# Two pre-normalised graph layers over 32 batches: one scratch write left out, and the order of four engines' work recut around it

## The chip, the cores and the metric

The kernel runs on one core of one Trainium2 chip. The metric is the time of one execution on the device in microseconds (us). A core has TensorE (matmuls, PE in the profile, its weight loads PEld), VectorE (DVE), ScalarE (ACT), GpSimd (POOL) and SyncE (SP), which issues all DMA transfers here. They run side by side and wait for one another through semaphores, which the kernel names and counts by hand.

## What is computed

`x` holds 32 batches of 256 rows (graph nodes) by 512 columns (features). Each layer normalises the rows, applies relu and adds its result to `x`.

```
h = relu(layernorm(x))
# first layer: attention over the 512 columns
q = wq . h;  k = wk . h                      # 512 values each, per batch
att[m, n] = softmax_n(leaky(q[n] + k[m]))    # slope 0.01
x = x + relu(adj @ (h @ att.T) + bm)
h = relu(layernorm(x))
# second layer: two kernels over the 256 rows
z_l = h @ W_lang.T;  z_g = h @ W_grav.T;  v = h @ W_V.T
A_l = relu(cosine(z_l, z_l)) * not_eye;  A_g = exp(-dist2(z_g, z_g) / (2 sigma^2)) * not_eye
K = w * rowstochastic(A_l * adj) + (1 - w) * rowstochastic(A_g * adj)
x = x + (K @ v) @ W_O.T
```

## The kernel before, in words

All of the work is in float32 accuracy: each operand of a matmul is split into a high part (rounded to the fast float32r type, copied by ScalarE) and a low part (the rest, subtracted by VectorE), and `product` (line 339) adds three matmuls: high by high, high by low, low by high. So nearly each result of TensorE passes through ScalarE (`..._hi`) and VectorE (`..._lo`) before TensorE can use it.

The loop goes over batches in *turns*. In turn b TensorE does the second layer of batch b, the weighted sum of the first layer for batch c = b + 1, the product with adj for batch a = b + 2, and the mixing for e = b - 1; ScalarE also normalises batch d = b + 3. The order of each engine's work is written out by hand in `first_turn`, `turn` and `last_turn`, one set for each engine (TensorE from line 556, ScalarE from 840, GpSimd from 958, VectorE from 1304); SyncE's is at line 310. An engine stops at its first wait that isn't met, and all behind it on that engine stands.

TensorE's order in a turn (lines 542 to 604): the projections of h2 on ul (30 matmuls, 256 columns), then on ug (9, and after another wait 21), the weighted sum (24, 512 columns), the product with adj (24, 258 columns), the Gram matrices (24), half of V (12), transposes of K (4), of the Gram rows (8) and of h2 (8), the mixing (12), the other half of V (12): 188 in all. The projections on ug use the PSUM banks in which V of the batch before stands, so they wait for the low part of V: `pe.wait_ge(s.v_lo_done, ...)`, once for each half. The projection on ul waits for `h2t_lo`.

The softmax of the first layer has a form that needs no matrix of exponentials: att is the larger of two outer products, built from exp of q and of k. VectorE builds the weights `pw` (`weights_p`, line 1067) from a row `r_row` and columns `a_col`, `b_col`; it builds the sums (`sum_p`, line 1053) from rows `a_row`, `b_row` and the column `r_col`. These need q and k both as columns (as TensorE leaves them, `qk`, 128 partitions of 2 x 4 values) and as rows on all partitions (`qk_rows`). The way from one to the other is through DRAM: `write_qk` writes `qk` to `qk_scratch`, and `read_qk` (line 262) reads it back to all partitions. The softmax also needs the maximum of q over the 512 columns: VectorE reduces `qk` to one value a partition (`top_q`, line 1024), `write_qk` writes these 128 values too (`q_top`, 4 bytes each) in a second DMA on the same semaphore, and `max_of_q` (line 1028) takes the maximum over the 128 values that have come back at the end of `qk_rows`. `rows_of` (line 1046) waits for `qk_rows` and does maximum, `clamp_row`, `bias_of_exps` and `clamp_col`; ScalarE's `exps`, `exp_row` and `exp_ab_rows` wait for its results, and in its order V's first high part (`high_v(b, 0)`) stands behind them.

```
def read_qk(c):
    sp.wait_ge(s.qk_out, 32 * c.n)
```

The names that the text uses: `gt_hi`, `gt_lo` and `qk` come from the product with adj (`high_gt`, `low_gt`); `t_hi`, `t_lo` ("T") from the projections; `h_hi`, `h_lo` are batch d's normalised input (`high_h`, `low_h`), used by the product with adj one turn later; `h2t_hi`, `h2t_lo` are the transposed input of the second layer; `rinv_col` is 1/sum of the softmax, which goes through DRAM as well; `copy_out` (ScalarE) copies a half of a batch's result out of PSUM for the store. In VectorE's order at the end of a turn stand the kernels' norms, `low_h2t(c)`, `rows_of(a)`, `low_h(d)`, `weights_p(a)`, `low_v(b, 0)` and half of `sum_p(a)`; at the start of the next one `low_v` of the other half.

## Time and profile before

| | us |
|---|---|
| median of 3 runs | 1207.98 (1206.6 to 1211.9) |
| the profiled execution, its own time | 1207.35 |
| its span, first to last instruction | 1205.6 |
| TensorE busy in it | 1102.7 (91%) |
| VectorE busy | 885.9 (73%) |
| ScalarE busy | 754.4 (63%) |
| mean granted clock of TensorE | 0.957 |

The profile is of one execution. Its times are counted from the first instruction. A turn n begins here with the first matmul of its projection on ul: turn 0 at 48.57 us, turn 1 at 83.52, turn 2 at 125.40, turn 18 at 704.77, turn 19 at 739.45, turn 30 at 1139.32, turn 31 (the last) at 1173.54. The granted clock is 1.00 at 2.4 GHz and 0.50 at 1.2 GHz. "Idle" of an engine is time without work; what the profile names behind the arrow is the work whose semaphore ended that idle time. In the tables a group of instructions is named by its output, an arrow and its inputs, buffer numbers left out; `banks` and `gram` are PSUM.

### The profile page before, as it was taken

To read this page: it belongs to the slowest core of one execution; us is meant where nothing else is said; L and a number is where in the kernel's file an instruction comes from. 1 tells how busy PE (TensorE), PEld (TensorE's weight loads), DVE (VectorE), ACT (ScalarE), POOL (GpSimd) and SP (SyncE) were. 2 spreads that over 40 slices of the span, in tenths; PEclk is the share of its full clock that TensorE was granted. 3 is DMA by queue.
4 is the path that set the end of the run, shared out by engine and by line. 5 is a ranking of instruction groups with operands and counts; after the bars stand their busy time and mean duration, and the time that the engine had idled before them with its cause. 6 is when DMAs were issued, how large, how long until landed. Compare 5 with 4: busy or idle time off the path is not lost. (4 is left out here: it accounts for less than half of the span.)

```text
span 1205.6 us, 17496 instructions
## 1 busy us (share of the span) xinstructions
PE 1102.7 (91%) x6175; PEld 963.0 (80%) x6175; DVE 885.9 (73%) x2418; ACT 754.4 (63%) x1400; POOL 73.3 (6%) x107
## 2 busy tenths in 40 slices
PE   9978989899989999989899898998988999989998
PEld 6967877787778887878788787887777788878886
DVE  6758877768877778877678777778876778776575
ACT  5546666656666657656666666666666566766463
POOL 0000000000000000000000000000000000000000
PEclk9998999999989999989999999999999998999999
DMA  6111321221331222321221232222331312331211
GB/s 227 38 29 19 73 72 38 64 65 53 73 73 34 68 64 54 73 72 34 68 64 54 73 73 32 70 65 54 73 73 29 74 49 68 73 73 30 55 36 53
DMA packets 60022, 74.21 MB, mean 62 GB/s; under 512 B 25120, under 2 KB 33568, under 8 KB 59936
## 3 DMA queue, kind: packets, MB, share of 16 engines
q1 hardware_dynamic: 59936, 73.10, 24.4%
q8 instruction: 49, 0.80, 0.4%
q14 instruction: 37, 0.30, 0.1%
HBM read 56.04 MB, written 17.05 MB: 61 GB/s over the span
## 5 line engine op out<-in xcount | busy, mean ns | idle before, releaser
L343 PE MATMUL banks<-h2t_hi,ug_hi 128*128 128x256 f32 x320 | 113.9, 356 | 90.3 <-DVE v_lo L978 90.1
L343 PEld LDWEIGHTS banks<-h2t_hi,ug_hi 128*128 128x128 f32 x320 | 77.4, 242 | 101.8 <-DVE v_lo L978 101.6
L1029 DVE TENSOR_REDUCE q_max<-qk_rows 128x1 f32<-128x128 f32 x31 | 8.9, 286 | 146.1 <-DMA qk_rows<-qk_scratch 146.1
L934 POOL TENSOR_TENSOR rstd<-var_eps,minus_half 128x2 f32<-128x2 f32 x64 | 49.2, 768 | 995.8 <-DVE var_eps L991 995.8
L344 PE MATMUL banks<-h2t_lo,ug_hi 128*128 128x256 f32 x320 | 106.7, 333 | 0.0
L345 PE MATMUL banks<-h2t_hi,ug_lo 128*128 128x256 f32 x320 | 106.0, 331 | 0.0
L675 ACT ACTIVATE h<-xt,shift,rstd 128x512 f32<-128x512 f32 x128 | 97.5, 810 | 5.7 <-DVE shift L1008 3.9
L368 PE MATMUL banks<-pw_hi,gt_hi 128*128 128x512 f32 x248 | 99.9, 403 | 1.2 <-DVE pw_lo L1076 1.1
L343 PE MATMUL banks<-m_hi,h2t_hi 128*128 128x512 f32 x256 | 100.7, 393 | 0.0
L345 PE MATMUL banks<-m_hi,h2t_lo 128*128 128x512 f32 x256 | 100.1, 391 | 0.0
L344 PE MATMUL banks<-m_lo,h2t_hi 128*128 128x512 f32 x256 | 99.8, 390 | 0.0
L343 PE MATMUL gram<-t_hi,h2t_hi 128*128 128x512 f32 x256 | 99.7, 389 | 0.0
L345 PE MATMUL gram<-t_hi,h2t_lo 128*128 128x512 f32 x256 | 99.6, 389 | 0.0
L344 PE MATMUL gram<-t_lo,h2t_hi 128*128 128x512 f32 x256 | 99.6, 389 | 0.0
L369 PE MATMUL banks<-pw_lo,gt_hi 128*128 128x512 f32 x248 | 99.6, 402 | 0.0
L370 PE MATMUL banks<-pw_hi,gt_lo 128*128 128x512 f32 x248 | 98.6, 397 | 0.0
L692 ACT ACTIVATE a_col<-qk,q_bias 128x4 f32<-128x4 f32 x32 | 9.5, 298 | 138.8 <-DVE q_bias L1033 138.8
L343 PE MATMUL banks<-h2t_hi,ul_hi 128*128 128x256 f32 x320 | 90.5, 283 | 0.3 <-DVE h2t_lo L1097 0.3
L344 PE MATMUL banks<-h2t_lo,ul_hi 128*128 128x256 f32 x320 | 90.5, 283 | 0.0
L345 PE MATMUL banks<-h2t_hi,ul_lo 128*128 128x256 f32 x320 | 90.4, 283 | 0.0
L730 ACT ACTIVATE yn<-h,bm_col 128x512 f32<-128x512 f32 x62 | 75.1, 1213 | 22.7 <-DVE h L1086 22.7
L1060 DVE SCALAR_TENSOR_TENSOR h<-stage_a,r_col 128x512 f32<-128x512 f32 x124 | 87.7, 747 | 0.0
(220 smaller groups left out, 3169.5 us busy)
## 6 DMA issues: line engine op xcount, KB each, us to landing
qk_rows<-qk_scratch SPq DMA_DIRECT2D x31, 576.0 KB, 4.8
xt<-in_x SPq DMA_DIRECT2D x32, 512.0 KB, 6.5
out_x<-result SPq DMA_DIRECT2D x31, 512.0 KB, 5.6
wcat<-rinv_scratch SPq DMA_DIRECT2D x31, 256.0 KB, 4.7
stage_b<-norm_scratch SPq DMA_DIRECT2D x31, 256.0 KB, 3.5
stage_a<-in_wl SPq DMA_DIRECT2D x4, 256.0 KB, 5.2
stage_b<-in_wg SPq DMA_DIRECT2D x1, 1024.0 KB, 8.5
yn<-in_wo_t SPq DMA_DIRECT2D x2, 256.0 KB, 8.5
```

The lines of the kernel that those rows point to most:

```text
L343: nc.tensor.matmul(dst, lh, rh, start=(starts and n == 0), stop=False, skip_group_check=onto)
L344: nc.tensor.matmul(dst, lh, rl, start=False, stop=False, skip_group_check=onto)
L345: last = nc.tensor.matmul(dst, ll, rh, start=False, stop=(ends and n == len(pairs) - 1), skip_group_check=onto)
L368: nc.tensor.matmul(dst, gt_hi[:, j, rs], pw_hi[:, j, :], start=(j == 0), stop=False)
L369: nc.tensor.matmul(dst, gt_hi[:, j, rs], pw_lo[:, j, :], start=False, stop=False)
L370: last = nc.tensor.matmul(dst, gt_lo[:, j, rs], pw_hi[:, j, :], start=False, stop=(j == FT - 1))
L675: nc.scalar.activation(done[0][:, r, :], src[:, r, :], ACT.Relu, bias=shift[:, which, r:r + 1], scale=rstd[:, which, r:r + 1]).then_inc(do ...
L692: nc.scalar.activation(dst[:, :], qk[:, 0, :], ACT.Exp, bias=q_bias[:, k:k + 1], scale=(1.0, SLOPE)[k]).then_inc(s.exps_done, 1)
L730: nc.scalar.activation(yn[:, r, :].rearrange("q (t p) -> q t p", t=FT), ys[:, r, :].rearrange("q (p t) -> q t p", t=FT), ACT.Relu, bias=bm ...
L934: nc.gpsimd.tensor_tensor(dst, src, minus_half[:, :], ALU.pow).then_inc(done, 1)
L1029: nc.vector.reduce_max(q_max[:, :], q_row, AX_X).then_inc(s.q_max_done, 1)
L1060: nc.vector.scalar_tensor_tensor(out=p_of_row[:, t % 2, :], in0=a_row, scalar=r_col[:, t:t + 1], in1=b_row, op0=ALU.mult, op1=ALU.max, acc ...
```

## The change

- `q_top` is no longer written for the batches after the first: `qk_scratch` and `qk_rows` lose its 128 values, `write_qk` its second DMA, `read_qk` waits for 16 instead of 32, and `max_of_q` takes the maximum over the 512 values of q's row.
- The copies of q and k out of PSUM leave `low_gt` and become `take_qk`, which stands ahead of both halves of `low_gt` and of `aggregate2`.
- In VectorE's turn `rows_of(a)` stands ahead of `low_h2t(c)`, and `low_h` moves to the next turn, behind `low_p`; in ScalarE's turn `high_h` moves to the next turn, behind `high_pw`, and `copy_out(e, 1)` from the start of the next turn to the end of this one.
- In the first turn VectorE does `rows_of(c)`, `weights_p(c)` and half of `sum_p(c)` ahead of T's low parts, and ScalarE the exponentials between T's high parts.
- In the last turn TensorE does 4 matmuls whose result nobody reads ahead of `transpose_last_k`, and 4 behind it (`spin`).

```diff
--- before.py
+++ after.py
@@ -110,7 +110,7 @@
         q_bias = sb("q_bias", [P, 2])
         a_col = sb("a_col", [P, FT])
         b_col = sb("b_col", [P, FT])
-        qk_rows = sb("qk_rows", [P, 2 * N + P])
+        qk_rows = sb("qk_rows", [P, 2 * N])
         r_row = sb("r_row", [P, N])
         r_col = sb("r_col", [P, FT])
         den_col = sb("den_col", [P, FT])
@@ -169,8 +169,8 @@
         END_KT_BANK, END_OUT_BANK = 2, [3, 2]
         Q_ROW_BANK, K_ROW_BANK = 4, 7
 
-        qk_scratch = nc.dram_tensor("qk_scratch", [1, 2 * N + P], f32)
-        q_part, k_part, top_part = slice(0, N), slice(N, 2 * N), slice(2 * N, 2 * N + P)
+        qk_scratch = nc.dram_tensor("qk_scratch", [1, 2 * N], f32)
+        q_part, k_part = slice(0, N), slice(N, 2 * N)
         rinv_scratch = nc.dram_tensor("rinv_scratch", [P, FT], f32)
         norm_scratch = nc.dram_tensor("norm_scratch", [P, 2 * RT], f32)
 
@@ -253,14 +253,11 @@
 
             def write_qk(c):
                 sp.wait_ge(s.qk_done, FT * (c.n + 1))
-                sp.dma_start(qk_scratch[0, 0:2 * N].rearrange("(s p j) -> p s j", p=P, j=FT), qk[:, :, :],
+                sp.dma_start(qk_scratch[0, :].rearrange("(s p j) -> p s j", p=P, j=FT), qk[:, :, :],
                              allow_slow_non_contiguous=True).then_inc(s.qk_out, 16)
-                sp.wait_ge(s.q_top_done, c.n + 1)
-                sp.dma_start(qk_scratch[0, top_part].rearrange("(p s) -> p s", s=1), q_top[:, :],
-                             allow_slow_non_contiguous=True).then_inc(s.qk_out, 16)
 
             def read_qk(c):
-                sp.wait_ge(s.qk_out, 32 * c.n)
+                sp.wait_ge(s.qk_out, 16 * c.n)
                 sp.dma_start(qk_rows[:, :], qk_scratch[0, :].partition_broadcast(P)).then_inc(s.qk_in, 16)
 
             def write_rinv(c):
@@ -463,11 +460,15 @@
                         [(kt_hi[:, m, rs], kt_lo[:, m, rs], v_hi[m][:, :], v_lo[m][:, :])
                          for m in range(RT)]).then_inc(s.out_done, 1)
 
+            def spin(dst, count):
+
+                for n in range(count):
+                    nc.tensor.matmul(bank[dst][:, :], m_lo[:, 0, 0:P], m_lo[:, 0, :], start=True, stop=True)
+
             def warm_up():
 
                 pe.wait_ge(s.warm_ready, 1)
-                for n in range(WARM_UPS):
-                    nc.tensor.matmul(bank[WARM_BANK][:, :], m_lo[:, 0, 0:P], m_lo[:, 0, :], start=True, stop=True)
+                spin(WARM_BANK, WARM_UPS)
 
             def part_of_u(u, stage, d, k):
                 last = nc.tensor.matmul(bank[U_BANK[u][d]][:, d * P:N], stage[:, k, d * P:(d + 1) * P],
@@ -656,7 +657,11 @@
                 mix_at_end(e, 0)
                 mix_at_end(e, 1)
                 values(b, 1)
+                pe.wait_ge(s.al_done, b.n + 1)
+                pe.wait_ge(s.dist_done, b.n + 1)
+                spin(LAST_OUT_BANK[0], 4)
                 transpose_last_k(b)
+                spin(LAST_OUT_BANK[0], 4)
                 pe.wait_ge(s.v_lo_done, RT * B)
                 mix_last(b, 0)
                 mix_last(b, 1)
@@ -839,16 +844,16 @@
 
             def first_turn():
                 b, c, a, d = FIRST, batch(1), batch(2), batch(3)
+                exps(c)
                 high_tl(b, 0)
+                exp_row(c)
                 high_tl(b, 1)
+                exp_ab_rows(c, qk_rows[:, q_part])
                 high_tg(b, 0)
-                exp_row(c)
+                high_pw(c, 0, 2)
                 high_tg(b, 1)
-                exps(c)
-                high_pw(c, 0, 2)
+                high_pw(c, 2, FT)
                 high_v(b, 0)
-                high_pw(c, 2, FT)
-                exp_ab_rows(c, qk_rows[:, q_part])
                 normalised(a, xt[a.x], (h, s.h_done), 0, s.shift1)
                 high_h(a)
                 copy_s(b, 0)
@@ -859,7 +864,6 @@
                 normalised(c, xt[c.x], (h2, s.h2_done), 1, s.shift2)
                 high_h2t(c)
                 normalised(d, xt[d.x], (h, s.h_done), 0, s.shift1)
-                high_h(d)
                 high_v(b, 1)
                 exps(a)
                 exp_row(a)
@@ -869,8 +873,9 @@
                 c, a, d, e = after(b, 1), after(b, 2), after(b, 3), after(b, -1)
                 if b.n > 1:
                     high_v(e, 1)
-                    copy_out(after(e, -1), 1)
                 high_pw(c, 0, FT)
+                if adj:
+                    high_h(a)
                 high_tl(b, 0)
                 sort_norms(e)
                 high_tl(b, 1)
@@ -890,7 +895,6 @@
                 high_h2t(c)
                 if norm0:
                     normalised(d, xt[d.x], (h, s.h_done), 0, s.shift1)
-                    high_h(d)
                 if adj:
                     exps(a)
                     exp_row(a)
@@ -898,10 +902,10 @@
                 act.wait_ge(s.out_done, RT * b.n)
                 high_v(b, 0)
                 copy_out(e, 0)
+                copy_out(e, 1)
 
             def last_turn(b, e):
                 high_v(e, 1)
-                copy_out(after(e, -1), 1)
                 sort_norms(e)
                 high_tl(b, 0)
                 high_tl(b, 1)
@@ -1012,12 +1016,16 @@
                 dve.wait_ge(s.h_hi_done, RT * (a.n + 1))
                 nc.vector.tensor_tensor(h_lo[:, :, :], h[:, :, :], f(h_hi[:, :, :]), ALU.subtract).then_inc(s.h_lo_done, RT)
 
+            def take_qk(c, pairs):
+                for i, pair in enumerate(pairs):
+                    j = 2 * i
+                    dve.wait_ge(s.gt_hi_done, FT * c.n + j + 2)
+                    nc.vector.tensor_copy(qk[:, :, j:j + 2].rearrange("q s j -> q j s"),
+                                          pair[:, :, C:CQ]).then_inc(s.qk_done, 2)
+
             def low_gt(c, pairs, first=0):
                 for i, pair in enumerate(pairs):
                     j = 2 * (first + i)
-                    dve.wait_ge(s.gt_hi_done, FT * c.n + j + 2)
-                    nc.vector.tensor_copy(qk[:, :, j:j + 2].rearrange("q s j -> q j s"),
-                                          pair[:, :, C:CQ]).then_inc(s.qk_done, 2)
                     nc.vector.tensor_tensor(gt_lo[:, j:j + 2, 0:C], pair[:, :, 0:C], f(gt_hi[:, j:j + 2, 0:C]),
                                             ALU.subtract).then_inc(s.gt_lo_done, 2)
 
@@ -1045,7 +1053,7 @@
 
             def rows_of(c):
                 dve.wait_ge(s.qk_in, 16 * c.n)
-                max_of_q(c, qk_rows[:, top_part])
+                max_of_q(c, qk_rows[:, q_part])
                 clamp_row(c, qk_rows[:, k_part])
                 bias_of_exps(c)
                 clamp_col(c)
@@ -1213,6 +1221,7 @@
             low_h(FIRST)
             statistics1(batch(1))
             aggregate1(batch(1))
+            take_qk(FIRST, FIRST_GT_PAIRS)
             low_gt(FIRST, FIRST_GT_PAIRS)
             top_q(FIRST)
             dve.wait_ge(s.tri_done, 3)
@@ -1247,10 +1256,10 @@
             residual(FIRST, 0)
             residual(FIRST, 1)
             statistics2(FIRST)
+            take_qk(batch(1), GT1_PAIRS)
             low_gt(batch(1), GT1_PAIRS[0:1])
             aggregate2(FIRST)
             low_gt(batch(1), GT1_PAIRS[1:2], 1)
-            top_q(batch(1))
             mask_u(1, 2)
             mask_u(1, 3)
             minus_mean_rstd(FIRST, 1, s.rstd2, s.shift2)
@@ -1303,15 +1312,16 @@
 
             def first_turn():
                 b, c, a, d = FIRST, batch(1), batch(2), batch(3)
+                rows_of(c)
+                weights_p(c, 0, FT)
                 low_t(b, 0, s.tl_hi_done, banks23, s.tl_lo_done)
-                rows_of(c)
+                sum_p(c, 0, 2)
                 minus_mean_rstd(a, 0, s.rstd1, s.shift1)
                 low_t(b, 1, s.tg_hi_done, banks01, s.tg_lo_done)
-                weights_p(c, 0, FT)
+                sum_p(c, 2, FT)
                 low_p(c, 0, 2)
+                low_p(c, 2, FT)
                 low_v(b, 0)
-                low_p(c, 2, FT)
-                sum_p(c, 0, FT)
                 low_h(a)
                 dve.wait_ge(s.rinv_in, 16 * c.n)
                 scale_y(c, 0)
@@ -1319,9 +1329,9 @@
                 residual(c, 0)
                 residual(c, 1)
                 statistics2(c)
+                take_qk(a, GT_PAIRS)
                 aggregate2(c)
                 low_gt(a, GT_PAIRS)
-                top_q(a)
                 minus_mean_rstd(c, 1, s.rstd2, s.shift2)
                 statistics1(d)
                 aggregate1(d)
@@ -1329,7 +1339,6 @@
                 minus_mean_rstd(d, 0, s.rstd1, s.shift1)
                 low_h2t(c)
                 rows_of(a)
-                low_h(d)
                 low_v(b, 1)
                 weights_p(a, 0, FT)
                 sum_p(a, 0, 2)
@@ -1341,6 +1350,8 @@
                 sum_p(c, 2, FT)
                 low_p(c, 0, 2)
                 low_p(c, 2, FT)
+                if adj:
+                    low_h(a)
                 low_t(b, 0, s.tl_hi_done, banks23, s.tl_lo_done)
                 low_t(b, 1, s.tg_hi_done, banks01, s.tg_lo_done)
                 kernels(e)
@@ -1355,13 +1366,12 @@
                 residual(c, 1)
                 statistics2(c)
                 if adj:
+                    take_qk(a, GT_PAIRS)
                     low_gt(a, GT_PAIRS[0:1])
                 aggregate2(c)
                 combine(e)
                 if adj:
                     low_gt(a, GT_PAIRS[1:2], 1)
-                if adj:
-                    top_q(a)
                 minus_mean_rstd(c, 1, s.rstd2, s.shift2)
                 if norm0:
                     statistics1(d)
@@ -1370,11 +1380,9 @@
                 norms_of(b)
                 if norm0:
                     minus_mean_rstd(d, 0, s.rstd1, s.shift1)
-                low_h2t(c)
                 if adj:
                     rows_of(a)
-                if norm0:
-                    low_h(d)
+                low_h2t(c)
                 if adj:
                     weights_p(a, 0, FT)
                 low_v(b, 0)
```

## Rows read from the trace of the kernel before

**Rows 1.** The page's first part: busy time, share of the span, instructions of each engine
```profile
PE 1102.7 (91%) x6175; PEld 963.0 (80%) x6175; DVE 885.9 (73%) x2418; ACT 754.4 (63%) x1400; POOL 73.3 (6%) x107
```
**Rows 2.** The waits: engine and line, released by: us in total, times, longest us
```profile
DVE q_max L1029 <- DMA qk_rows<-qk_scratch: 146.1, 30, 7.4
...
PE banks L343 <- DVE v_lo L978: 90.1, 51, 5.2
```
**Rows 3.** Busy time by stretch: turns 2 to 29, then turns 18, 0, 1, 30
```profile
core 0: us, PE busy (x) PEld busy (x) DVE busy (x) ACT busy (x) POOL busy (x), PEclk, DMA share, GB/s
125.40:1139.32 1013.92, 932.40 (x5266) 820.08 (x5265) 760.36 (x2066) 651.03 (x1200) 61.93 (x83) 0.96 0.25 60
704.77:739.45 34.68, 32.27 (x190) 28.14 (x188) 27.18 (x74) 23.22 (x43) 2.24 (x3) 1.00 0.25 52
48.57:83.52 34.95, 30.46 (x173) 26.22 (x172) 24.12 (x61) 19.13 (x35) 3.32 (x5) 0.95 0.09 23
83.52:125.40 41.88, 35.62 (x188) 31.24 (x189) 26.48 (x73) 22.80 (x42) 2.24 (x3) 0.88 0.21 42
1139.32:1173.54 34.22, 30.58 (x165) 26.47 (x164) 23.82 (x63) 20.85 (x37) 1.55 (x2) 0.95 0.21 52
```
**Rows 4.** Timeline of TensorE, turn 19: start, us, operation, [idle before, releaser]
```profile
746.14 0.39 PE L343 MATMUL banks<-h2t_hi,ug_hi 128*128 128x256 f32 x1 [2.94 <-DVE v_lo L978]
...
748.08 0.58 PE L343 MATMUL banks<-h2t_hi,ug_hi 128*128 128x256 f32 x1 [0.61 <-DVE v_lo L978]
```
**Rows 5.** Timeline of VectorE, end of turn 18 and start of turn 19
```profile
726.71 0.17 DVE L1019 COPY qk<-banks 128x4 f32<-128x4 f32 x1
...
734.84 1.23 DVE L1097 TENSOR_TENSOR h2t_lo<-banks,h2t_hi 128x1024 fp32r<-128x1024 f32 x1
741.27 0.28 DVE L1029 TENSOR_REDUCE q_max<-qk_rows 128x1 f32<-128x128 f32 x1 [5.21 <-DMA qk_rows<-qk_scratch]
...
742.25 1.22 DVE L1013 TENSOR_TENSOR h_lo<-h,h_hi 128x1024 fp32r<-128x1024 f32 x1
743.57 1.92 DVE L1071 TENSOR_SCALAR pw<-r_row,a_col,b_col 128x512 f32<-128x512 f32 x4
...
747.34 0.69 DVE L978 TENSOR_TENSOR v_lo<-banks,v_hi 128x512 fp32r<-128x512 f32 x1
...
749.50 1.21 DVE L1076 TENSOR_TENSOR pw_lo<-pw,pw_hi 128x1024 fp32r<-128x1024 f32 x1
```
**Rows 6.** Timeline of ScalarE, end of turn 18 and start of turn 19
```profile
724.60 1.17 ACT L687 CAST gt_hi<-banks 128x256 fp32r<-128x256 f32 x4
...
742.24 0.30 ACT L692 ACTIVATE a_col<-qk,q_bias 128x4 f32<-128x4 f32 x1 [4.89 <-DVE q_bias L1033]
...
744.66 0.57 ACT L736 CAST v_hi<-banks 128x512 fp32r<-128x512 f32 x1
```
**Rows 7.** Timeline of SyncE's queue, turn 18: start and length of the issue
```profile
728.72 0.36 SPq L256 DMA_DIRECT2D qk_scratch<-qk  x1
...
736.35 0.33 SPq L264 DMA_DIRECT2D qk_rows<-qk_scratch  x1
```
**Rows 8.** DMA issues: engine, operation, count, KB each, median us from issue to landing
```profile
qk_rows<-qk_scratch SPq DMA_DIRECT2D x31, 576.0 KB, 4.8
...
qk_scratch<-qk SPq DMA_DIRECT2D x31, 4.0 KB, 2.2
qk_scratch<-q_top SPq DMA_DIRECT2D x31, 0.5 KB, 7.2
rinv_scratch<-rinv_col SPq DMA_DIRECT2D x31, 2.0 KB, 1.4
```
**Rows 9.** Timeline of VectorE, turn 18: the maximum over four values
```profile
729.20 0.15 DVE L1026 TENSOR_REDUCE q_top<-qk 128x1 f32<-128x4 f32 x1
```
**Rows 10.** Timeline of VectorE and TensorE, turn 0
```profile
53.20 1.23 DVE L1286 TENSOR_TENSOR t_lo<-banks,t_hi 128x1024 fp32r<-128x1024 f32 x1 [1.44 <-POOL adj_off L955]
...
56.65 1.22 DVE L1286 TENSOR_TENSOR t_lo<-banks,t_hi 128x1024 fp32r<-128x1024 f32 x1 [1.17 <-ACT t_hi L736]
...
79.48 0.45 PE L401 MATMUL banks<-ident,h 128*128 128x128 f32 x1 [3.09 <-ACT h L675]
```

## The prediction

> **What bounds the kernel now.** The page comes first: TensorE is busy for 91% of the span [rows 1], so a change pays only where it takes away TensorE's idle time or its slow clock. The waits say where that is: 90.1 us of TensorE's idle time is spent ahead of the projection on ug, in waits for the low part of V, up to 5.2 us at a time, and VectorE itself waits 146.1 us for `qk_rows`, up to 7.4 us at a time [rows 2]. The stretches give the floor. Turns 2 to 29 last 1013.92 us, with TensorE busy for 932.40 at a mean granted clock of 0.96. Turn 18 had the full clock (2.4 GHz) throughout: 34.68 us, of which TensorE was busy for 32.27 [rows 3]. So a turn with neither idle time nor a slow clock takes 32.27 us, against a mean of 1013.92 / 28 = 36.21. Of the 3.94 us between them, (1013.92 - 932.40) / 28 = 2.91 is idle time and the other 1.03 the halved clock that follows it.
>
> What holds V's low part back is read in turns 18 and 19 (from 704.77 and from 739.45). TensorE has finished with ul 3.75 us after the turn began (746.14 - 2.94 - 739.45) and stands for 2.94 us, then 0.61 more for the second half of V [rows 4]. VectorE had been idle for 5.21 us before 741.27, until `qk_rows` landed; from there it goes without a pause through the row maximum, `r_row`, `h_lo`, `pw` and the sums to the second `v_lo`, which ends at 748.03, 6.76 us later [rows 5]. ScalarE has waited 4.89 us for the same rows before it can copy V [rows 6]. SyncE issued the writing of q and k at 728.72 and its reading back only at 736.35 [rows 7]. That is 7.63 us, and the issues view says who took it: the write of `qk` lands in 2.2 us, the 0.5 KB of `q_top` behind it takes 7.2 [rows 8].
>
> **The change, part by part.**
>
> *q_top goes.* Its reduction (0.15 us, [rows 9]) and its write are removed, and the reading then waits for the first write alone: 2.2 us instead of 7.6, so 5.4 earlier. The maximum is now taken over 512 values rather than 128. By the 4 values in 0.15 us [rows 9] and 128 in 0.28 [rows 5], a value costs about 1.1 ns, so 512 take 0.71: +0.43 us on VectorE. The bounds are 0 and 0.6. The reading moves 512 KB instead of 576; I keep its 4.8 us.
>
> *q and k copied ahead.* Now the write goes out at 728.72, behind the second copy; the first copy starts at 726.71 [rows 5] and both can stand there, since all four gt_hi copies ended by 725.77 [rows 6]. The second one (0.1 us) now lies ahead of the low parts, the statistics' closing and POOL's power; TensorE's next need of them is behind it by microseconds. The write goes at about 726.95, 1.8 us earlier. With the frame of a turn at full speed (turn 18's own less its 2.41 us of idle time, 34.68 - 32.27), the write goes at 726.95 - 704.77 - 2.41 = 19.8, lands at 22.0, and the rows are in at 26.9. VectorE reaches them at 734.84 - 704.77 - 2.41 = 27.7, where `h2t_lo` stood [rows 5]. So its wait of 4 to 5 us goes, with 0.8 to spare.
>
> *The rows ahead of h2t_lo, h_lo moved to the next turn.* `h2t_lo` (1.23 us) takes the very place of `h_lo` (1.22 us) in the chain of rows 5, so the chain to the second `v_lo` keeps its 6.76 us, plus the 0.43: 27.7 + 7.2 = 34.9, or 2.6 us into the next turn. TensorE asks for it at 3.75 + 1.33 = 5.1 (746.14 to 747.47, [rows 4]): 2.5 to spare. `h2t_lo` itself ends at 27.7 + 0.98 + 0.43 + 1.23 = 30.3, and the next ul projection asks for it at 32.3: 2.0 to spare. Its price, should the rows be late: whatever they are late by over 2 us stops TensorE at the start of the turn. The `pw_lo` pair starts 2.16 us behind the start of the second `v_lo` (749.50 - 747.34, [rows 5]), thus at 4.1, and the first is there at 5.3; the weighted sum starts at 3.75 times 2 = 7.5. On ScalarE `h_hi` (two copies) and on VectorE `h_lo` now stand before T's parts: 4.1 + 2 x 1.21 + 1.22 + 2 x 1.22 = 10.2 us for the last `t_lo`. TensorE asks for it behind 24 products of the weighted sum, at 0.17 us each even by the turn's mean (32.27 / 188 products), so after 11.6. All cost nothing, by 1.4 us at the least.
>
> *copy_out(e, 1) a turn earlier* puts one copy (about 0.5 us) ahead of V's second high part: ScalarE does exps to V in 2.4 us [rows 6], starts at 29.1, ends both output copies by about 32.8 and V's second half by 33.7, before VectorE wants it at 34.2. On SyncE's queue the norms' write is no longer stuck behind the rows' reading; POOL's three powers keep their order.
>
> So in turns 2 to 29 no wait is left: 28 x 32.27 = 903.6, which is **110.3 us less**. Turn 30 loses its idle 3.64 us and about 0.05 x 34.2 = 1.7 of clock [rows 3]: **5.3 less**.
>
> *Turn 0.* VectorE starts it at 53.20, released by POOL's adj_off [rows 10]. The rows take 1.4 us to 54.6; ScalarE, now waiting there with its exps first, does three small ones, a T copy and exp_row (0.7) by 56.4; `pw` 1.92, `t_lo` 1.22, two sums 1.3 (what is left in rows 5 between `pw` and the second `v_lo` beside the first), `t_lo` 1.22: the second `t_lo` ends at 62.1 instead of 57.87 [rows 10]. TensorE wants it at about 58.5, so it stands for 3.6 us, and again for some 1.6 until V's low part. About 5.3 us are lost there. But the turn has 3.09 us of idle time before h2's transposes [rows 10] and 4.49 in all [rows 3]; what comes then starts about 1 us later than now (y's sums come first, so 1/sum goes out 1.7 us earlier). With a stretch of halved clock behind the new gap I take **+1.0**, bounds -0.5 and +4.
>
> *Turn 1* held the longest wait for V's low part, 5.2 us [rows 2], 6.3 of idle time in all, and ran at a mean clock of 0.88 [rows 3]. Its rows now come 7 us earlier. With pw's low parts 1.1 us late it takes 32.3 + 1.1 = 33.4 instead of 41.88: **8.5 less**, bounds 5 and 9.6.
>
> *Start and end.* The first copies wait for all four gt_hi copies: +0.3, bounds 0 and 0.7. The 8 products of spin stand in two waits of the last turn, for K and its low part; at 0.17 to 0.25 us each they cost 2 at the most were there no cover, and I take +0.1. No trace shows what they would save; the clock of the last turn was full enough that I take nothing.
>
> **Sum**: -110.3 - 5.3 + 1.0 - 8.5 + 0.3 + 0.1 = -122.7, against the profiled execution's 1207.35 us: 1084.6. The median of the runs is 0.6 higher, 1207.98, so about 1085.
>
> **What the skill says against it.** `qk` is still written in 256 pieces of 16 bytes, as small as `rinv_col`'s, which land in 1.4 us [rows 8]. The Trainium skill (DMA: Bandwidth & Descriptors, the table at its head and "Anatomy of one DMA") says that below 512 B the engine does read-modify-write, and that completion waits for the write receipt, longest in HBM. By that rule the 7.2 us might belong to all the small pieces and stay. The two writes share a semaphore, so the profile's split of 2.2 and 7.2 is an inference; `rinv_col` speaks against the rule, the 4-byte pieces of `q_top` would be its worst case.
>
> **The rivals.**
> - *The small pieces of qk carry the 7.9 us.* Then the rows land at 19.8 + 7.9 + 4.8 = 32.5, `h2t_lo` at 35.1: TensorE stands 2.9 us at each turn's start, about as long as now, with 0 to 1 us of clock: 35.2 to 36.1 a turn, 1165 to 1191. For it: the shared semaphore. Against: rows 8 on `rinv_col`. Chance 0.07.
> - *A shorter wait stays*, on `h2t_lo`, V or `pw_lo`, because landings scatter or a chain is 2 to 3 us longer than I sum: 0.5 to 1.5 us a turn, so 1099 to 1127, more with clock. For it: spare times of only 1.4 to 2.5 us. Chance 0.17.
> - *Slower.* `h2t_lo` now queues behind the wait for `qk_rows`. Each us by which the rows come after 29.7 delays the ul projection itself, 28 us over the kernel. It decides at 29.7 + 3.94 = 33.6, 6.7 us later than I have it; at 34 it gives about 1220. It needs a write slower than today's with less to write; rows 7 and 8 speak against. Chance 0.03.
> - *No change*: TensorE's stop only moves, to T's parts behind `h_lo` or to K, at the same length. VectorE is busy 27.18 of 34.68 us [rows 3], so there is room. Chance 0.04.
>
> **The numbers.** The forecast has 0.69, with its own range from 1079 (turn 0 and 1 at their best bounds) to 1093. To hold 0.8 the range takes in the nearer half of the shorter wait: 1079 to 1108. A difference of 0.5%, 6 us, is about what a measurement of this kernel can tell from none. Faster: 0.69 + 0.17 + 0.07 = 0.93; same 0.04; slower 0.03.
>
> **What would show it.** Right: in turns 2 to 29 no TensorE wait for `v_lo` over 0.3 us, granted clock 1.00, 32.3 us a turn; the write of `qk` landing in 2.2 us and VectorE's wait for `qk_rows` near 0; a maximum of 0.7 us; a gap of 3 to 4 us in turn 0 at 58. Wrong: the write landing in 6 us or more, a wait of TensorE for `h2t_lo` at a turn's start, or another wait of the same size.

## The result, and the profile after

| | before | after |
|---|---|---|
| median of 8 runs each, in us, on the same chip | 1209.65 (1206.6 to 1211.9) | 1061.9 (1061.72 to 1062.93) |
| ratio after / before, with its 95% interval | | 0.8781 [0.877, 0.8792] |
| the profiled execution's own time | 1207.35 | 1061.91 |
| its span | 1205.6 | 1060.2 |
| mean granted clock of TensorE | 0.957 | 0.998 |

The kernel is faster by 12.2%. The forecast was 1085 us with a range down to 1079: the direction and the mechanism are right, the gain is 23 us larger than was summed, and the time lies outside the range.

The first part of the page of after, to be read beside [rows 1], with its row for the granted clock over 40 slices (each digit is a slice of 26.5 us, in tenths of full speed): TensorE is now busy nearly all the time, and no slice shows a halved clock. A stretch of 3.41 us of it in turn 0 is too short to be seen there.

```profile
PE 1048.2 (99%) x6183; PEld 922.5 (87%) x6183; DVE 891.2 (84%) x2387; ACT 752.8 (71%) x1400; POOL 73.4 (7%) x107
...
PEclk9999999999999999999999999999999999999999
```

The stretches of after: turns 2 to 29, turn 18 alone, then turns 0, 1 and 30. They answer to [rows 3], in the same columns.

```profile
116.46:999.40 882.94, 882.94 (x5266) 783.23 (x5265) 764.79 (x2040) 651.08 (x1204) 61.97 (x83) 1.00 0.24 67
621.00:652.53 31.53, 31.53 (x190) 27.97 (x188) 27.37 (x75) 23.29 (x44) 2.24 (x3) 1.00 0.25 69
48.82:83.47 34.65, 30.50 (x173) 26.13 (x172) 24.71 (x61) 18.80 (x35) 3.36 (x5) 0.95 0.10 23
83.47:116.46 32.99, 31.86 (x188) 28.11 (x189) 29.88 (x81) 24.90 (x48) 2.24 (x3) 1.00 0.18 39
999.40:1028.10 28.70, 28.70 (x165) 25.10 (x164) 20.65 (x55) 17.86 (x30) 1.55 (x2) 1.00 0.17 39
```

In turns 2 to 29 the first two numbers are equal: in 882.94 us TensorE has no idle time, and its granted clock is 1.00. A turn takes 882.94 / 28 = 31.53 us. That is less than the 32.27 that turn 18 of before was *busy* [rows 3], with the same 188 products, and it is the riddle of this result: a floor read from the busy time was not the floor.

SyncE's queue in turn 18 of after: start and length of the issue. Its turn began at 621.00.

```profile
639.51 0.36 SPq L256 DMA_DIRECT2D qk_scratch<-qk  x1
641.08 0.33 SPq L261 DMA_DIRECT2D qk_rows<-qk_scratch  x1
648.15 0.33 SPq L274 DMA_DIRECT2D norm_scratch<-norms  x1
```

The reading goes 1.57 us behind the writing, where it was 7.63 [rows 7]. The DMA issues of after answer to [rows 8]: KB each, median us from issue to landing.

```profile
qk_rows<-qk_scratch SPq DMA_DIRECT2D x31, 512.0 KB, 4.0
...
qk_scratch<-qk SPq DMA_DIRECT2D x31, 4.0 KB, 2.1
rinv_scratch<-rinv_col SPq DMA_DIRECT2D x31, 2.0 KB, 1.4
```

The timeline of VectorE, end of turn 18 and start of turn 19 of after (turn 19 begins at 652.53), to be read beside [rows 5]:

```profile
639.22 0.27 DVE L1023 COPY qk<-banks 128x4 f32<-128x4 f32 x2
...
647.76 0.68 DVE L1037 TENSOR_REDUCE q_max<-qk_rows 128x1 f32<-128x512 f32 x1
...
649.14 1.22 DVE L1105 TENSOR_TENSOR h2t_lo<-banks,h2t_hi 128x1024 fp32r<-128x1024 f32 x1
650.62 1.91 DVE L1079 TENSOR_SCALAR pw<-r_row,a_col,b_col 128x512 f32<-128x512 f32 x4 [0.26 <-ACT r_row L707]
652.45 0.68 DVE L982 TENSOR_TENSOR v_lo<-banks,v_hi 128x512 fp32r<-128x512 f32 x1
...
654.39 0.69 DVE L982 TENSOR_TENSOR v_lo<-banks,v_hi 128x512 fp32r<-128x512 f32 x1
...
656.54 2.35 DVE L1084 TENSOR_TENSOR pw_lo<-pw,pw_hi 128x1024 fp32r<-128x1024 f32 x2
658.80 1.22 DVE L1017 TENSOR_TENSOR h_lo<-h,h_hi 128x1024 fp32r<-128x1024 f32 x1
```

The maximum has no bracket: VectorE comes to it with no wait, since the rows landed 4.0 us behind their issue at 641.08, at 645.1. The only wait left in this chain is `pw` for ScalarE, 0.26 us. The second `v_lo` ends at 655.08, 2.55 us into the turn, and TensorE asks for it at 4.7 (30 products of ul and 9 of ug at 0.12 us each, start to start).

What is left of waits is in turns 0 and 1. TensorE's timeline of after there, only the rows with a wait; they answer to [rows 10]:

```profile
62.32 0.61 PE L340 MATMUL gram<-t_hi,h2t_hi 128*128 128x512 f32 x1 [3.40 <-DVE t_lo L1295]
...
83.47 0.35 PE L340 MATMUL banks<-h2t_hi,ul_hi 128*128 128x256 f32 x1 [0.75 <-DVE h2t_lo L1105]
...
92.02 0.47 PE L365 MATMUL banks<-pw_hi,gt_hi 128*128 128x512 f32 x1 [1.13 <-DVE pw_lo L1084]
```

The gap in turn 0 is the one that was forecast (3.6 us until 62.1; measured 3.40 until 62.32), and so is `pw_lo` being late in turn 1 (1.1; measured 1.13). The second stop that was forecast for turn 0, some 1.6 us ahead of V's low part, isn't there: behind the gap TensorE runs at half clock and comes to V later.

### The profile page after: what moved, and what is told of

It is laid out like the page before. It is cut to its first block, busy times and chain, and to the rows that moved or that the text cites. A ratio compares the mean times of both kernels' runs of the same rounds, so it can differ in the third digit from the quotient of the medians.

```text
span 1060.2 us, 17452 instructions
## 1 busy us (share of the span) xinstructions
PE 1048.2 (99%) x6183; PEld 922.5 (87%) x6183; DVE 891.2 (84%) x2387; ACT 752.8 (71%) x1400; POOL 73.4 (7%) x107
## 4 chain that ended last, share of the span: by engine, by line
PE 96%; DVE 2%; ACT 1%; DMA 0%; issue 0%; POOL 0%; SPq 0%; DVEq 0%; ACTq 0%
PE banks L342 18%; PE banks L340 18%; PE banks L341 18%; PE gram L340 6%; PE gram L341 6%; PE gram L342 6%; PE banks L366 6%; PE banks L365 5%; PE banks L367 5%; PE gram L427 3%; PE banks L398 3%; PE banks L446 1%; PE banks L474 1%; DMA wcat<-in_adj_wq_wk 0%; DVE pw L1079 0%
## 5 line engine op out<-in xcount | busy, mean ns | idle before, releaser
L365 PE MATMUL banks<-pw_hi,gt_hi 128*128 128x512 f32 x248 | 97.4, 393 | 1.1 <-DVE pw_lo L1084 1.1
L741 ACT COPY stage_a<-gram 128x512 f32<-128x512 f32 x64 | 37.7, 590 | 76.7 <-PE gram L342 76.4
L340 PE MATMUL banks<-h2t_hi,ug_hi 128*128 128x256 f32 x320 | 90.6, 283 | 0.0
L341 PE MATMUL banks<-h2t_lo,ug_hi 128*128 128x256 f32 x320 | 90.6, 283 | 0.0
L342 PE MATMUL banks<-h2t_hi,ug_lo 128*128 128x256 f32 x320 | 90.5, 283 | 0.0
L741 ACT CAST t_hi<-banks 128x512 fp32r<-128x512 f32 x128 | 72.5, 597 | 19.9 <-PE banks L342 19.9
L987 DVE BATCH_NORM_STATS2 stats<-xt 128x6 f32<-128x512 f32 x128 | 81.9, 682 | 4.0 <-DMA xt<-in_x 4.0
```

Source lines behind the costliest of these rows:

```text
L340: nc.tensor.matmul(dst, lh, rh, start=(starts and n == 0), stop=False, skip_group_check=onto)
L341: nc.tensor.matmul(dst, lh, rl, start=False, stop=False, skip_group_check=onto)
L342: last = nc.tensor.matmul(dst, ll, rh, start=False, stop=(ends and n == len(pairs) - 1), skip_group_check=onto)
L365: nc.tensor.matmul(dst, gt_hi[:, j, rs], pw_hi[:, j, :], start=(j == 0), stop=False)
L741: nc.scalar.copy(dst, src).then_inc(done, 1)
L987: nc.vector.bn_stats(stats[:, which, r, :], src[:, r, :]).then_inc(stat_sem, 1)
```

## The experiments

All ratios are to the kernel before, on the same chip in the same session; before took between 1208 and 1242 us from one session to another, so times are compared by ratio or with their neighbours in that session. The kernels are named by their labels.

**e1_no_top_alone**: the kernel before with nothing but `q_top` left out.

```diff
-        qk_rows = sb("qk_rows", [P, 2 * N + P])
+        qk_rows = sb("qk_rows", [P, 2 * N])
...
-                sp.wait_ge(s.q_top_done, c.n + 1)
-                sp.dma_start(qk_scratch[0, top_part].rearrange("(p s) -> p s", s=1), q_top[:, :],
-                             allow_slow_non_contiguous=True).then_inc(s.qk_out, 16)
...
-                sp.wait_ge(s.qk_out, 32 * c.n)
+                sp.wait_ge(s.qk_out, 16 * c.n)
...
-                max_of_q(c, qk_rows[:, top_part])
+                max_of_q(c, qk_rows[:, q_part])
...
-                top_q(a)
```

> The kernel before with one part of the change alone: q_top's reduction and its write are left out for the batches after the first, the reading waits for the write of qk alone, and the maximum is taken over 512 values; every order stays as before. Theory (the late rows are the whole stop, and the 4-byte write is the whole lateness): the write of qk lands in about 2.2 us, the rows are in before VectorE asks for them, the second v_lo ends some 3.7 us into the turn against TensorE's need at 4.7, so turns 2 to 29 take 31.5 us each as in the changed kernel, and the kernel 1062 to 1067 us. Rival (the copying ahead and the reordering carry part of it): a wait of 0.5 to 2 us a turn stays, 1077 to 1120 us. Rival (the 16-byte pieces of qk are slow too): no write lands under 6 us, 1165 us or more.

Measured: 1064.64 us (before 1231.57), ratio 0.8659 [0.8632, 0.8686]. Its turns 2 to 29:

```profile
118.35:1001.28 882.93, 882.93 (x5266) 783.24 (x5264) 767.15 (x2038) 650.96 (x1201) 61.77 (x83) 1.00 0.24 67
```

The same 31.53 us a turn, and no idle time, with the maximum starting at 28.06 in the turn and `h2t_lo` and `h_lo` where they stood. So leaving out the one write of 0.5 KB, with its reduction, gives practically the whole gain. What remains to the changed kernel lies in turns 0 and 1, which together take 69.1 us here and 67.6 in after.

**e2_top_back**: the changed kernel with `q_top`, its write and the maximum over 128 values put back, the copies, the order and all else as changed.

```diff
-                sp.wait_ge(s.qk_out, 16 * c.n)
+                sp.wait_ge(s.qk_out, 32 * c.n)
...
                 if adj:
                     take_qk(a, GT_PAIRS)
+                    top_q(a)
                     low_gt(a, GT_PAIRS[0:1])
```

> The changed kernel with q_top written and read as before. Theory: the rows land 7.9 + 4.8 us behind the copies, 31.3 us into the turn instead of 24.1; h2t_lo now stands behind them and ends at 34.0, so TensorE stops for about 2.4 us ahead of the projection on ul and not ahead of ug; 34.0 us a turn at the full clock, 1135 us, and up to 1185 with halved clock behind the stops. Rival (the new order alone is worth the gain): 1062 to 1070 us.

Measured: 1201.18 us (before 1231.57), ratio 0.9763 [0.9736, 0.9791], slower than expected: 36.1 us a turn on average. Its waits (engine, line and what it waited for: us in total, times, longest):

```profile
DVE q_max L1040 <- DMA qk_rows<-qk_scratch: 171.3, 30, 8.2
...
PE banks L343 <- DVE h2t_lo L1108: 92.4, 30, 5.7
```

and its DMA issues:

```profile
qk_scratch<-qk SPq DMA_DIRECT2D x31, 4.0 KB, 2.3
qk_scratch<-q_top SPq DMA_DIRECT2D x31, 0.5 KB, 7.7
```

TensorE's stop has moved from V's low part to `h2t_lo` at the start of the turn, as the prediction's rivals said that it would if the rows stayed late. Why the stop is as long as before, though the copies stand earlier in the order: in two turns read, the write is issued 20.3 us into the turn instead of 18.5. The copies of q and k start 20.0 us into it, where after has 18.2 (both counted from the first product of ul). TensorE now starts its turn when `h2t_lo` is ready, and VectorE, whose work follows `h2t_lo`, has lost the lead on TensorE that it has in after; so the copies, and the rows behind them, come later again. This is read from the two traces and was not tried by itself. That feedback was not in my expectation.

**e3_copies_back**: the changed kernel with the copies of q and k back in `low_gt`.

```diff
                     j = 2 * (first + i)
+                    if c.n:
+                        dve.wait_ge(s.gt_hi_done, FT * c.n + j + 2)
+                        nc.vector.tensor_copy(qk[:, :, j:j + 2].rearrange("q s j -> q j s"),
+                                              pair[:, :, C:CQ]).then_inc(s.qk_done, 2)
...
-                    take_qk(a, GT_PAIRS)
                     low_gt(a, GT_PAIRS[0:1])
```

> The changed kernel with the copies of q and k back inside low_gt, the second one behind combine. The write goes out 1.7 us later (20.2 us into the turn instead of 18.5) and the rows land at about 25.8 instead of 24.1, still before VectorE asks for them at 26.8. Theory (the copying ahead is worth nothing once q_top is gone): turns stay at 31.53 us, the kernel 1062 us, within 1. Rival: a wait of VectorE for the rows in some turns, 1065 us or more.

Measured: 1062.52 us (before 1208.43), ratio 0.8796 [0.8777, 0.8816]; 31.53 us in turns 2 to 29, turn 1 0.8 us longer. VectorE did wait for the rows, five times, 2.8 us in all and 0.9 at the most; in turns 2 to 29 that cost TensorE nothing.

**e4_order_back**: the changed kernel with `low_h2t` ahead of `rows_of`, and `high_h` and `low_h` back in the turn before.

```diff
-                if adj:
-                    high_h(a)
...
+                low_h2t(c)
                 if adj:
                     rows_of(a)
-                low_h2t(c)
+                if norm0:
+                    low_h(d)
...
-                if adj:
-                    low_h(a)
```

> The changed kernel with low_h2t ahead of rows_of, and high_h and low_h at the end of the turn before, as they stood. The second v_lo ends 1.2 us later, 3.8 us into the turn, against TensorE's need at 4.7. Theory (0.9 us are left, so the order is worth nothing in the steady turns): 31.53 us a turn, 1062 to 1063 us. Rival: a stop at v_lo, 1065 us or more.

Measured: 1062.26 us, ratio 0.8792 [0.8774, 0.881]; turns of 31.53, turn 1 0.4 us longer. Neither e3 nor e4 can be told from after. With `q_top` gone the rows are early enough in either order.

**e5_first_turn_back**: turn 0 of ScalarE and VectorE in the order of before, all else as changed.

```diff
-                rows_of(c)
-                weights_p(c, 0, FT)
                 low_t(b, 0, s.tl_hi_done, banks23, s.tl_lo_done)
-                sum_p(c, 0, 2)
+                rows_of(c)
                 minus_mean_rstd(a, 0, s.rstd1, s.shift1)
                 low_t(b, 1, s.tg_hi_done, banks01, s.tg_lo_done)
-                sum_p(c, 2, FT)
+                weights_p(c, 0, FT)
...
```

> The changed kernel with the orders of VectorE and ScalarE in the first turn as before. The stop of 3.4 us at 62 with its stretch of halved clock goes, and the one of about 3 us ahead of h2's transposes comes back, as the kernel with q_top alone left out has it (turns 0 and 1 took 69.1 us there against 67.65). Theory (the new order of the first turn is a small gain, the stop only moves): 1063 to 1064 us. Rival (my prediction's term, a loss of 1.0 in turn 0): 1061 us.

Measured: 1062.78 us, ratio 0.8639 [0.8618, 0.8659]. Turn 0 took 35.45 us in its profile, with stops of 0.33, 1.29 and 3.09, the last ahead of h2's transposes as in [rows 10].

**e6_no_spin**: the changed kernel without the 8 products of `spin` and their two waits.

```diff
-                pe.wait_ge(s.al_done, b.n + 1)
-                pe.wait_ge(s.dist_done, b.n + 1)
-                spin(LAST_OUT_BANK[0], 4)
                 transpose_last_k(b)
-                spin(LAST_OUT_BANK[0], 4)
```

> The changed kernel without the 8 matmuls that nobody reads in the last turn. The last turn took 32.09 us with them and 32.06 without in the kernel before. Theory (they fill waits that stay as long): 1061.9 us, within 0.2. Rival (they keep the clock up for the last products): 1 us or more slower.

Measured: 1062.08 us, ratio 0.8634 [0.8613, 0.8654]; the last turn took 32.09 us with them and without them, and 32.06 in before.

**e9_changed_again**: the changed kernel itself, beside e5 and e6.

> The changed kernel as it is, timed once more beside the next three on one chip, since they differ from it by a few us at the most. 1062 us, within 0.5.

Measured: 1062.48 us (before 1231.22), ratio 0.8635 [0.8614, 0.8657]. So e5 and e6 are not distinguishable from the change, within 0.4 us of median. The profiled execution of e9 had the same stop of 3.4 us in turn 0, but the clock was halved for 6.83 us, from 61.4 to 68.2, where the first profile of after had 3.41, and turn 0 took 35.8 us instead of 34.65. In the profiles of e3 and e4, with the same order at this place and the same stop of 3.39 us, the clock stayed at 1.00: there TensorE stopped 1.34 and 1.32 us more for V's low part, and turn 0 took 34.64. So 3.41 us of halved clock made turn 0 no longer: they took the place of that second stop. One profile of turn 0 is uncertain by about 1 us.

**e12_first_turn_mixed**: an attempt at better than both: the rows first, but T's first low part ahead of the weights, and on ScalarE three of T's high parts ahead of the exponentials.

```diff
                 rows_of(c)
-                weights_p(c, 0, FT)
                 low_t(b, 0, s.tl_hi_done, banks23, s.tl_lo_done)
-                sum_p(c, 0, 2)
-                minus_mean_rstd(a, 0, s.rstd1, s.shift1)
+                weights_p(c, 0, FT)
                 low_t(b, 1, s.tg_hi_done, banks01, s.tg_lo_done)
+                minus_mean_rstd(a, 0, s.rstd1, s.shift1)
+                sum_p(c, 0, 2)
...
```

> The changed kernel with a third order in the first turn: ScalarE copies the three T parts that are ready before it waits for the exponentials' bias, and VectorE does the rows, the first T part, pw, the second T part, then all sums. Theory (the price of the new first turn is that T's parts wait for the exponentials): TensorE stands 0.6 us at 59 instead of 3.4 at 62, then about 3 us for V's low part, 1/sum goes out 1.8 us earlier, and turns 0 and 1 get 1.5 to 3.5 us shorter: 1058.5 to 1060.5 us. Rival (the waits only swap places): 1062 us, within 0.5.

Measured: 1062.0 us, median of 5 from 1060.15 to 1062.5, ratio 0.863 [0.8609, 0.8651]. The profiled execution was the fastest of the five: turn 0 in 33.04 us, no halved clock there, but a stop of 2.75 for V's low part. Its median is not apart from that of the change and lies above the 1058.5 to 1060.5 that was expected: nothing is shown for it.

**e7_one_stop** and **e8_two_stops** ask why the floor, the shortest time that TensorE's own work lets a turn take, was 0.74 us too high. If the busy time shown in a turn with stops contains some of each stop, then a changed kernel into which I put stops again must show more than 31.53 us of "busy" a turn, at full clock. In e7 the second `v_lo` is moved behind `pw_lo`; in e8 both are moved, the first between the two `pw_lo`.

```diff
-                if b.n > 1:
-                    low_v(e, 1)
                 sum_p(c, 2, FT)
                 low_p(c, 0, 2)
                 low_p(c, 2, FT)
+                if b.n > 1:
+                    low_v(e, 1)
```

```diff
-                if b.n > 1:
-                    low_v(e, 1)
                 sum_p(c, 2, FT)
                 low_p(c, 0, 2)
+                if b.n > 1:
+                    low_v(e, 0)
                 low_p(c, 2, FT)
+                if b.n > 1:
+                    low_v(e, 1)
...
-                low_v(b, 0)
```

> The changed kernel with one stop of TensorE a turn made on purpose: VectorE does low_v(e, 1) behind both low_p instead of ahead of sum_p, so the second part of the projection on ug has to wait until about 6.4 us instead of starting at 4.7. Theory (a stop costs more than the idle time that the profile shows, since the last matmul's end is drawn late and the first ones behind the stop start slower): the turn less its idle time is about 31.8 us at the full clock, 0.26 more than the changed kernel's 31.53, a turn takes 33.4 us, the kernel 1115 us, up to 1160 with halved clock. Rival (TensorE's own work became 0.74 us a turn shorter through something else in the change): the turn less its idle time stays 31.53.

> The changed kernel with two stops a turn, where the kernel before had them: low_v(e, 0) moves from the end of the turn to behind the first low_p of the next one, low_v(e, 1) behind the second. The first stop is about 1.1 us, the second 0.7. Theory (each stop hides 0.26 us or more): the turn less its idle time is 32.05 us or more at the full clock, near the 32.27 of the kernel before; a turn takes 33.8 us, the kernel 1125 us and more with halved clock. Rival: the turn less its idle time stays 31.53.

Measured: e7 1115.05 us, ratio 0.9064 [0.9042, 0.9086]; e8 1115.35, ratio 0.9066 [0.9044, 0.9088]. The stretch of turns 2 to 29 and the wait for V of e7:

```profile
116.52:1050.83 934.31, 889.89 (x5266) 784.50 (x5264) 767.31 (x2040) 648.84 (x1204) 61.81 (x83) 1.00 0.23 64
...
PE banks L340 <- DVE v_lo L982: 45.8, 29, 1.6
```

and of e8:

```profile
116.16:1050.61 934.45, 897.16 (x5265) 786.06 (x5264) 767.37 (x2039) 649.36 (x1204) 61.77 (x83) 1.00 0.23 63
...
PE banks L340 <- DVE v_lo L982: 38.4, 58, 0.9
```

The second number over 28 turns is the apparent busy time of a turn: 31.53 without a stop (after, e1), 889.89 / 28 = 31.78 with one, 897.16 / 28 = 32.04 with two. The work is the same and the clock is 1.00 in all of them: each stop puts 0.25 us into the busy time. Turn by turn, the stop costs 33.37 - 31.53 = 1.84 us in e7 where the view shows 1.59. The two stops of e8, read in one turn as 0.93 and 0.40 us, were shorter than expected (1.1 and 0.7), and so its turn takes 33.37 too and not 33.8.

Where these 0.25 us sit is seen at the stop itself. TensorE's timeline in turn 18 of before, last product of ul, first two of ug:

```profile
708.24 0.28 PE L345 MATMUL banks<-h2t_hi,ul_lo 128*128 128x256 f32 x1
710.32 0.39 PE L343 MATMUL banks<-h2t_hi,ug_hi 128*128 128x256 f32 x1 [1.80 <-DVE v_lo L978]
710.54 0.28 PE L344 MATMUL banks<-h2t_lo,ug_hi 128*128 128x256 f32 x1
```

The same place in turn 18 of after:

```profile
624.47 0.28 PE L342 MATMUL banks<-h2t_hi,ul_lo 128*128 128x256 f32 x1
624.59 0.28 PE L340 MATMUL banks<-h2t_hi,ug_hi 128*128 128x256 f32 x1
624.71 0.28 PE L341 MATMUL banks<-h2t_lo,ug_hi 128*128 128x256 f32 x1
```

Without a stop the starts are 0.12 us apart, though each product is shown as 0.28 long, since products overlap. With one they are 2.08 and 0.22 apart: 2.06 us more than 0.24 in all, of which the view calls 1.80 idle. The other 0.26 is the overlap that the last product before the stop has lost (0.28 - 0.12 = 0.16), and the later start of the second one behind it (0.10).

A stop can also be too short to be shown at all. In the same turn of before, the last product of ug and the first two of the weighted sum, and the `pw_lo` that the sum waits for:

```profile
714.76 0.28 PE L345 MATMUL banks<-h2t_hi,ug_lo 128*128 128x256 f32 x1
715.03 0.47 PE L368 MATMUL banks<-pw_hi,gt_hi 128*128 128x512 f32 x1
715.34 0.39 PE L369 MATMUL banks<-pw_lo,gt_hi 128*128 128x512 f32 x1
...
713.68 1.21 DVE L1076 TENSOR_TENSOR pw_lo<-pw,pw_hi 128x1024 fp32r<-128x1024 f32 x1
```

and in turn 18 of after:

```profile
628.07 0.28 PE L342 MATMUL banks<-h2t_hi,ug_lo 128*128 128x256 f32 x1
628.19 0.39 PE L365 MATMUL banks<-pw_hi,gt_hi 128*128 128x512 f32 x1
628.42 0.40 PE L366 MATMUL banks<-pw_lo,gt_hi 128*128 128x512 f32 x1
```

The starts are 0.27 and 0.31 us apart in before, 0.12 and 0.23 in after, and no idle time is shown, since the last product is drawn 0.28 long. `pw_lo` had been ready for only 0.14 us (714.89). Of the ten turns of before whose weighted sum starts between 560 and 900 us, three have these longer distances, and in each of them `pw_lo` was ready 0.14 or 0.15 us before the sum started; in the other seven it was ready at least 0.65 us before, and the distances are 0.12 and 0.23 to 0.01. So turn 18 had a third stop, of 0.22 or 0.23 us, all of it counted as busy.

The last five kernels ask **why the write of `q_top` was slow**. Each is the changed kernel with one more write behind that of `qk`, waited for by the reading as `q_top` was; its values are not read by anyone. They differ in its shape in DRAM, e10 in the size of its pieces too.

```diff
+        extra_scratch = nc.dram_tensor("extra_scratch", [P, 1], f32)
...
+                sp.dma_start(extra_scratch[:, :], qk[:, 0, 0:1],
+                             allow_slow_non_contiguous=True).then_inc(s.qk_out, 16)
...
-                sp.wait_ge(s.qk_out, 16 * c.n)
+                sp.wait_ge(s.qk_out, 32 * c.n)
```

This is e13 (128 pieces of 4 bytes, side by side). In e14 the scratch is `[P, 4]`, in e15 `[P, 16]`, in e11 `[P, N]`, of which only `[:, 0:1]` is written, so that the 4-byte pieces lie 16, 64 and 2048 bytes apart; in e10 it is `[P, FT]`, written whole from `qk[:, 0, :]`: 128 pieces of 16 bytes.

> The changed kernel with a second write in the place of q_top's that the reading waits for too, but of the 128 x 16 bytes of q (to a scratch of its own that nobody reads). It asks what made q_top's write slow. Theory (4-byte pieces side by side are slow, 16-byte ones are not): the second write lands within 3.5 us of the first one's issue, 1062 us. Rival (any second write on the same queue and semaphore takes 7 us): TensorE stops for over 2 us a turn, about 1200 us.

> As the run before, but with 128 pieces of 4 bytes that lie 2048 bytes apart in DRAM, where q_top's lay side by side in 512 bytes. Theory (pieces that share a small stretch of DRAM wait for one another): it lands within 3.5 us, 1062 us. Rival (a 4-byte piece is slow by itself): 7 us or more, 1190 to 1210 us. I give the two about even chances.

> The changed kernel with the extra second write as 128 pieces of 4 bytes side by side in 512 bytes, as q_top's lay, but from qk and without the wait for q_top. Theory (pieces of 4 bytes that share a small stretch of DRAM are slow): it lands in 7 us or more and the kernel takes 1190 to 1210 us. Rival (q_top's write was slow for another reason, its source tile or the wait before it): it lands in 2.5 us, 1062 us.

> As the run before, with the 4-byte pieces 16 bytes apart, so as densely as the 16-byte pieces of qk begin. Theory (what counts is how many pieces fall into one stretch of 64 bytes or so: four here, 32 times 4 bytes side by side give sixteen): between, 2.5 to 5 us, the rows in time or nearly, 1062 to 1100 us. Rival (what counts is that the pieces are below 16 bytes and close): 7 us, 1190 us or more.

> As the run before, with the 4-byte pieces 64 bytes apart. Theory (each has its own stretch of 64 bytes): lands in about 2.5 us as at 2048 bytes, 1062 us. Rival (the stretch is larger): 4 us or more, over 1065 us.

| kernel | pieces of the extra write | lands in (median; range) | us | ratio |
|---|---|---|---|---|
| e10 | 16 B, side by side | 2.5 (1.5 to 4.8) | 1063.39 | 0.8801 [0.8781, 0.882] |
| e11 | 4 B, 2048 B apart | 2.5 (1.9 to 3.0) | 1063.16 | 0.8801 [0.8779, 0.8823] |
| e15 | 4 B, 64 B apart | 2.7 (1.5 to 5.1) | 1062.77 | 0.8559 [0.8534, 0.8584] |
| e14 | 4 B, 16 B apart | 2.7 (1.5 to 5.5) | 1065.2 | 0.8578 [0.8547, 0.861] |
| e13 | 4 B, side by side | 8.1 (7.2 to 9.2) | 1184.5 | 0.9539 [0.9512, 0.9567] |

Of e13, e14 and e15 there are two runs each, beside a before of 1241.84 us; of e10 and e11 four each, beside one of 1208.43. e13 was expected at 1190 us or more.

The DMA issue and TensorE's wait of e13:

```profile
extra_scratch<-qk SPq DMA_DIRECT2D x31, 0.5 KB, 8.1
...
PE banks L343 <- DVE h2t_lo L1108: 81.0, 29, 5.4
```

and the same issue of e14:

```profile
extra_scratch<-qk SPq DMA_DIRECT2D x31, 0.5 KB, 2.7
```

Same bytes, same count of pieces, same source, same queue: only their distance in DRAM makes 8.1 us of 2.7. It is neither that the pieces are small nor that there is a second DMA.

The traces also say where the time does not go. The DMA view of one turn of e13 from 609 to 610.5 us (its extra write was issued at 609.03):

```profile
DMA packets 416, 0.00 MB, mean 3 GB/s; under 512 B 416, under 2 KB 416, under 8 KB 416
...
extra_scratch<-qk SPq DMA_DIRECT2D x1, 0.5 KB, 8.2
```

and of e14 from 610.1 to 611.6 us (issued at 610.08):

```profile
DMA packets 416, 0.00 MB, mean 3 GB/s; under 512 B 416, under 2 KB 416, under 8 KB 416
...
extra_scratch<-qk SPq DMA_DIRECT2D x1, 0.5 KB, 1.5
```

In both kernels all 416 small packets, those of `qk` and of the extra write, are recorded within these 1.5 us. In e13 no packet of this queue follows until the write has landed and the rows are read at 617.27; before looks the same, with its 416 small packets in the first quarter of the 7.6 us from the issue of the first write to that of the reading (620.92 to 628.51). So by their records the DMA engines are done with the slow write as early as with the fast one, and some 7 us pass between their last packet and the landing. What happens in them no view shows, and it stays open. e13 also is a second price for late rows in the changed kernel: TensorE stopped at `h2t_lo`, up to 5.4 us.

## Why the prediction was right in kind and 23 us off in size

By its own terms, each against the profiled executions (1207.35 and 1061.91 us):

| term | predicted | measured | off by |
|---|---|---|---|
| turns 2 to 29 | -110.3 | 882.94 - 1013.92 = -131.0 | -20.7 |
| turn 30 | -5.3 | 28.70 - 34.22 = -5.5 | -0.2 |
| turn 0 | +1.0 | 34.65 - 34.95 = -0.3 | -1.3 |
| turn 1 | -8.5 | 32.99 - 41.88 = -8.9 | -0.4 |
| start | +0.3 | 48.82 - 48.57 = +0.25 | 0 |
| end | +0.1 | 32.09 - 32.06 = +0.03 | -0.1 |
| sum | -122.7 | -145.4 | -22.7 |

**The step that failed** is the sentence "So a turn with neither idle time nor a slow clock takes 32.27 us". It is the term of turns 2 to 29, mis-sized: the mechanism was right, no wait was left, but the floor is 31.53. 32.27 is turn 18's busy time, and that turn had two stops that the profile shows and one that it doesn't. Of the 0.74 between them, the starts of the products give 0.26 for each of the two shown stops, 0.52; e7 and e8, with stops in the same place in the changed kernel, give 0.25 each. The other 0.22 is the short stop for `pw_lo` at the start of the weighted sum: 0.14 before its first product and 0.08 in it (5.64 us in turn 18 of before, 5.56 in after). Its cause is read from the rows of ten turns; no run was made for it. All other stages take the same in both traces to 0.01 us. The price was 28 x 0.74 = 20.7 us. The correct floor could be read before the change: in any full-speed stage, from start to start. The 60 products of the two projections take 0.12 us each from start to start, as in the timeline of turn 18 above, 7.2 in all, where turn 18 of before has 10.26 - 2.41 = 7.85 for them. The floor had no bounds in the range either, though it was multiplied by 28, and this is why the measured time fell below 1079. The bounds that the prediction does give, of turns 0 and 1, the start and the end, add up to no less than about 1082, so its 1079 had 3 us to spare that no term accounts for.

**q_top.** Right, and e1 shows it alone: the slow write was all of the lateness. Its two sides also show that the profile's split of the two writes on one semaphore held: 2.1 us for `qk` with its companion gone [rows 8: 2.2]. The rival that the pieces of `qk` themselves carry the delay is out. The Trainium skill (DMA: Bandwidth & Descriptors, the table at its head) says that below 512 B the engine does read-modify-write, and makes no difference among such transfers; here pieces of 16 B side by side, and of 4 B at least 16 B apart, land in 1.4 to 2.7 us (medians, with no large transfer issued just ahead), and only 4 B side by side take 7.2 to 8.1. Whether the fast ones pay for such a thing too, these runs can't tell. The maximum over 512 values took 0.68 us (0.71 reckoned).

**Copies ahead, and the rows ahead of h2t_lo.** The times fell as reckoned: with the shorter floor, the write was issued 18.5 us into the turn, the rows were there at 24.1 and VectorE asked at 26.8, with 2.7 us to spare (0.8 predicted: the reading landed in 4.0 us instead of 4.8, the write was issued at 18.5 instead of 19.8, and the reading followed it after 1.57 instead of 2.2). Second `v_lo` 2.55 into the next turn (2.6); `h2t_lo` 29.4 in 31.5 (30.3 in 32.3); last `t_lo` 9.8 (10.2). "All cost nothing" is right. But e3 and e4 show that they also *give* nothing once `q_top` is gone; the prediction credited one sum to both and did not say which of them was needed. With the rest of the change they are worth 2.4% where the write of `q_top` stays (e2).

**copy_out, the start and the last turn** cost nothing beyond the 0.25 us at the start; spin saves nothing (e6).

**Turn 0 and turn 1.** The large stop of turn 0 and that of turn 1 have the forecast length at the forecast place. The forecast also added a second stop of 1.6 us and a stretch of halved clock; the traces show one or the other (1.3 us more of stop in e3 and e4, 3.41 us of halved clock in after), with the same turn of 34.64 or 34.65 us, 1.3 better than forecast. Only 6.83 us of halved clock, in e9's profile, bring it to 35.8, 0.2 better. Whether the new order of turn 0 pays is not settled: e5, e9 and e12 lie within 0.8 us of one another.

**The rival of slowness** had its price right in direction: in e2, rows that landed late stopped TensorE at the turn's start, not for V, at 36.1 us a turn. It did not come about since nothing was late.

## What to carry to other kernels

Take the floor of a stage from the distances between starts of back-to-back products, never from the busy time of a stretch with stops in it: each stop here hid some 0.25 us in "busy", a short one all of itself, and a loop multiplies it. When a chain waits for several DMAs on one semaphore, price each write by itself; a write of 0.5 KB can be the slowest step of the kernel. Leaving out one thing that is late can make the reordering around it worthless: try the smallest part of a change alone.
